# GroupNorm and linear attention over 16 images: the order of the work in one image's period is rebuilt

## The edit

The turn between images, the middle and the second half of the period are put in a new order on every engine. The second half's sums of image p come at the end of its own period, with the mean product of image p+1 among them; projections of the second half are issued in fours, with an output, two sums and an output behind each four. The first half's q is copied by VectorE and the second half's by ScalarE. The product with Wv goes to two column tiles of 256 columns in `ps_S`, the bias of v is the first term of it, and VK is copied out in four pieces, two by VectorE and two by ScalarE. In the prologue Wv and bv are loaded once part 5 (of parts 0 to 7) of image 0 has landed. `BY_ACT` is empty, so everything under `by_act` does nothing.

```diff
-    SLOTS1 = G // 2
+    FOURS = G // 4
+    LEFT = 9
+    BY_ACT = ()
 # sync
+            sp.wait_ge(s_x[0][PARTS - 3], R * 16)
             sp.dma_start(Wv_nat, Wv.rearrange("(o p) c -> p o c", p=P)).then_inc(s_wv, 16)
             sp.dma_start(bv_all[:, :], bv...).then_inc(s_small, 16)
 # gpsimd
+            nc.gpsimd.tensor_scalar(bv_all[:, :], bv_all[:, :], all_n[:, 0:1], 1.0, ALU.mult, ALU.mult)
                 if not first:
-                    for g in range(0, 6):
+                    for g in range(0, 7):
                         residual(p - 1, g)
 # scalar, in order of a period
+                    vk_copies(p - 1)
                     mean_taken(p, 1); variance_taken(p, 1); ...
                     bias_taken(p)
+                    ksum_taken(p)
                     k_out(p, 0, 0)
-                    ksum_taken(p)
                     k_out(p, 0, 1)
-                    q_out(p, 0)
                     kT_taken(p, 0, 0)
...
                     kT_taken(p, 0, 1)
+                    k_out(p, 1, 0)
+                    k_out(p, 1, 1)
+                    kT_taken(p, 1, 0)
                     mean_taken(p + 1, 0)
+                    kT_taken(p, 1, 1)
+                    q_out(p)
                     variance_taken(p + 1, 0)
 # tensor
             def product_vk(p):
-                pe.wait_ge(s_SC, p + 1)
+                pe.wait_ge(s_krows, p + 1)
+                for b in range(2):
+                    nc.tensor.matmul(ps_S[b * D:(b + 1) * D, 0:C // 2], ksum_rows[:, b * D:(b + 1) * D],
+                                     bv_all[:, b * C // 2:(b + 1) * C // 2], start=True, stop=False,
+                                     tile_position=(0, b * D))
                 for t in range(CC):
-                    last = nc.tensor.matmul(ps_ring[:, 1, :], SC[:, t, :], WvT[:, t, :], start=(t == 0),
-                                            stop=(t == CC - 1))
+                    pe.wait_ge(s_SC, p * CC + t + 1)
+                    for b in range(2):
+                        last = nc.tensor.matmul(ps_S[b * D:(b + 1) * D, 0:C // 2], SC[:, t, b * D:(b + 1) * D],
+                                                WvT[:, t, b * C // 2:(b + 1) * C // 2], start=False,
+                                                stop=(t == CC - 1), tile_position=(0, b * D))
 # the period
-                if not first:
-                    transpose_k(p - 1, 1, 0)
-                    for i in range(EACH):
-                        sum_pair(p - 1, 1, i)
-                        if i == 1:
-                            transpose_k(p - 1, 1, 1)
                 project(p, 0, 0); transpose_sum(p - 1); project(p, 0, 1); project(p, 0, 2); product_vk(p - 1)
-                mean_product(p, 1)
                 project(p, 0, 3)
                 for u in range(SLOTS0):
-                        for g in range(EARLY + 2 * u, EARLY + 2 * u + 2):
-                            project(p, 0, g)
                         output(p - 1, u)
                         if u == 0:
+                            mean_product(p, 1)
+                        if u == 1:
                             variance_product(p, 1)
                         if u == 4:
                             channel_product(p)
-                bias_product(p)
+                        if u == 5:
+                            bias_product(p)
+                        for g in range(EARLY + 2 * u, EARLY + 2 * u + 2):
+                            project(p, 0, g)
+                ksum_product(p)
                 output(p - 1, SLOTS0)
-                ksum_product(p)
                 transpose_k(p, 0, 0)
-                output(p - 1, SLOTS0 + 1)
-                for v in range(SLOTS1):
-                        for g in range(2 * v, 2 * v + 2):
+                for v in range(FOURS):
+                        for g in range(4 * v, 4 * v + 4):
                             project(p, 1, g)
-                        output(p - 1, G - SLOTS1 + v)
-                        sum_pair(p, 0, v)
+                        output(p - 1, SLOTS0 + 1 + 2 * v)
                         if v == 0:
                             transpose_k(p, 0, 1)
-                        if v == 5:
-                            mean_product(p + 1, 0)
-                        if v == 6:
-                            variance_product(p + 1, 0)
+                        sum_pair(p, 0, 2 * v)
+                        sum_pair(p, 0, 2 * v + 1)
+                        output(p - 1, SLOTS0 + 2 + 2 * v)
+                transpose_k(p, 1, 0)
+                sum_pair(p, 1, 0); sum_pair(p, 1, 1)
+                output(p - 1, G - 1)
+                mean_product(p + 1, 0)
+                sum_pair(p, 1, 2)
+                transpose_k(p, 1, 1)
+                sum_pair(p, 1, 3) ... sum_pair(p, 1, 5)
+                variance_product(p + 1, 0)
+                sum_pair(p, 1, 6); sum_pair(p, 1, 7)
 # vector, the period
-                    for i in range(XTS, EACH):
-                        transpose_pair(p - 1, 1, i)
-                    for g in range(LEFT, LEFT + 2):
-                        statistics(p, g)
+                    statistics(p, LEFT)
                     normalise_sum(p - 1)
-                    for g in range(LEFT + 2, G):
+                    for g in range(LEFT + 1, G - 1):
                         statistics(p, g)
-                    vk_taken(p - 1)
+                    vk_copies(p - 1)
+                    statistics(p, G - 1)
                 for u in range(SLOTS0):
                         result(p - 1, u)
                         transpose_ahead(p, u)          # u < 3
+                    q_out(p)
                     result(p - 1, SLOTS0)
...
+                for v in range(FOURS):
+                        result(p - 1, SLOTS0 + 1 + 2 * v)
+                        statistics(p + 1, 2 * v)
+                        result(p - 1, SLOTS0 + 2 + 2 * v)
+                        transpose_ahead(p, XTS + 2 * v)
+                        transpose_ahead(p, XTS + 2 * v + 1)
+                        statistics(p + 1, 2 * v + 1)
+                    transpose_ahead(p, EACH + XTS)
+                    result(p - 1, G - 1)
+                    for i in range(EACH + XTS + 1, 2 * EACH):
+                        transpose_ahead(p, i)
+                    for g in range(G // 2, LEFT):
+                        statistics(p + 1, g)
```

More of the change, by code:

```diff
@@ L42, in bass_groupnorm_linear_attention @@
     KTS = 3
-    LOAD_LAG = 1
     PART = 2
@@ L170, in bass_groupnorm_linear_attention @@
         misc_uses(("mean", 0, 0), ("var", 0, 0))
[L171 to L176, removed]
+        for p in range(IMAGES):
+            misc_uses(("mean", p, 1), ("var", p, 1), ("chan", p), ("bias", p), ("ksum", p))
+            misc_uses(("kT", p, 0, 0), ("kT", p, 0, 1), ("kT", p, 1, 0))
             if p + 1 < IMAGES:
-                misc_uses(("mean", p + 1, 0), ("var", p + 1, 0))
+                misc_uses(("mean", p + 1, 0))
+            misc_uses(("kT", p, 1, 1))
+            if p + 1 < IMAGES:
+                misc_uses(("var", p + 1, 0))
         def at_least(eng, s, value):
@@ L200, in out_banks, with by_act, acts_before, ring_free @@
             return ps_ring[:, :, :]
+        def by_act(p, g):
+            return p < IMAGES - 1 and g in BY_ACT
+        def acts_before(p, g):
+            return min(p, IMAGES - 1) * len(BY_ACT) + sum(by_act(p, k) for k in range(g))
+        def ring_free(eng, p, g):
+            if by_act(p, g):
+                eng.wait_ge(s_tmp, acts_before(p, g + 1))
+            else:
+                eng.wait_ge(s_done, p * G + g + 1 - acts_before(p, g + 1))
+        def results_done(eng, p, c):
+            eng.wait_ge(s_done, p * G + (c + 1) * PART - acts_before(p, (c + 1) * PART))
+            at_least(eng, s_sum, acts_before(p, (c + 1) * PART))
         def out_depth(p):
@@ L329, in residual, with add_taken @@
                                         ALU.mult, ALU.add).then_inc(s_res, 1)
+            def add_taken(p, g):
+                pool.wait_ge(s_res, p * G + g + 1)
+                pool.wait_ge(s_tmp, acts_before(p, g + 1))
+                xs = X[p % 2][:, g, :]
+                nc.gpsimd.tensor_tensor(xs, k_rows[:, :, :].rearrange("p i m -> p (i m)"), xs, ALU.add)\
+                    .then_inc(s_sum, 1)
             def ksum_times_beta(p):
@@ L351, in _ @@
                 if not first:
-                    for g in range(6, 11):
+                    for g in range(7, 12):
                         residual(p - 1, g)
@@ L356, in _ @@
                 if not first:
-                    for g in range(11, G):
+                    for g in range(12, G):
                         residual(p - 1, g)
+                    for g in range(G):
+                        if by_act(p - 1, g):
+                            add_taken(p - 1, g)
                 if p + 1 < IMAGES:
@@ L418, in k_out @@
                         act.wait_ge(s_misc, MISC[(*before, FILLS - 1)] + 1)
+                    if h and p > 0:
```

(105 more changed lines are left out.)

92 lines of the change are left out of this document (44 added, 48 removed).

## The program it belongs to

```python
def _gn(v, G=32, eps=1e-5):          # group norm, 16 channels a group
    ...
    return ((g - m) / jnp.sqrt(s + eps)).reshape(v.shape)

def _L0_conv_ref(x, Wq, bq, Wk, bk, Wv, bv, gamma):
    q = einsum('bcn,dc->bdn', xf, Wq) + bq      # D = 64, C = 512, n = 4096
    k = einsum('bcn,dc->bdn', xf, Wk) + bk
    v = einsum('bcn,oc->bon', xf, Wv) + bv
    vk = einsum('bcn,bdn->bcd', v, k)
    out = einsum('bcd,bdn->bcn', vk, q)
    return gamma * out + x

x = x + _L0_conv_ref(_gn(x), ...)    # x: (16, 512, 64, 64) float32
```

## The kernel as it stood

| | before |
|---|---|
| median of 3 runs | 1419.72 us (1418.86 to 1420.25) |
| the profiled execution: its time, its span | 1421.16 us, 1419.4 us |
| TensorE matmul busy | 1250.4 us (88%) |
| VectorE busy | 946.8 us (67%) |
| GpSimd busy | 540.1 us (38%) |
| ScalarE busy | 273.7 us (19%) |
| mean granted TensorE clock | 0.94 |
| `project` L580 | 547.2 us busy |
| `output` L634 | 287.4 us busy |
| `sum_pair` L604 | 271.6 us busy |
| `result` L771, one | 1224 ns |
| transposes of x L748, one | 1227 ns |
| k copies L421, one | 1110 ns |
| q copies L426, one | 1963 ns |
| TensorE's wait for the group sums, L544 <- L740 | 74.0 us in 17 waits, longest 19.6 |
| TensorE's wait for the k copies, L591 <- L421 | 37.4 us in 31 waits |

### Profiler output for the unedited kernel

One profiled execution on the slowest core, in us unless ns is written; L12 is line 12 of the kernel. 1 busy time (PEld: TensorE's weight loads), 2 busy tenths in 40 slices (PEclk: granted clock), 3 DMA queues, 4 the chain that ended last, 5 costly groups with the idle time before them and its releaser, 6 DMA issues.

```text
span 1419.4 us, 24709 instructions
## 1 busy us (share of the span) xinstructions
PE 1250.4 (88%) x10100; PEld 422.5 (30%) x10100; DVE 946.8 (67%) x1152; ACT 273.7 (19%) x550; POOL 540.1 (38%) x956
## 2 busy tenths in 40 slices
PE   0689899899998989899899998989899898998996
PEld 0333233232332323233232332323233232323321
DVE  4356766767767576766757767576776757776555
ACT  3211122120221201122120122212122120122210
POOL 1215245161623515244261624515244261524513
PEclk9789999999999999999999999999899999999998
DMA  9821857849486684847848496684848748495436
GB/s 249 211 60 52 275 149 211 248 118 285 119 251 195 181 246 120 273 131 237 238 121 277 115 268 171 200 246 119 268 119 254 222 128 269 124 276 154 125 113 238
DMA packets 83169, 271.66 MB, mean 191 GB/s; under 512 B 16752, under 2 KB 16752, under 8 KB 83056
## 3 DMA queue, kind: packets, MB, share of 16 engines
q1 hardware_dynamic: 42096, 135.82, 36.4%
q10 hardware_dynamic: 40960, 134.25, 28.9%
HBM read 135.79 MB, written 134.22 MB: 190 GB/s over the span
## 4 chain that ended last, share of the span: by engine, by line
PE 74%; DVE 15%; issue 3%; ACT 3%; DMA 2%; SPq 1%; ACTq 0%; POOL 0%; DVEq 0%
PE ps_p L580 36%; PE ps_ring L634 19%; PE ps_S L604 9%; DVE xT L748 8%; PE ps_ring L621 4%; DVE bn L735 4%; DVE X L771 4%; DMA bv_all<-in_L_conv_bv_dram 2%; PE ps_misc L591 2%; ACT k_rows L421 2%; PE ps_ring L614 1%; PE ps_misc L550 1%; PE ps_misc L544 1%; ACT q_rows L426 1%; SPq L219 0%
## 5 line engine op out<-in xcount | busy, mean ns | idle before, releaser
L580 PE MATMUL ps_p<-X,W_fold 32*128 32x512 f32 x4096 | 547.2, 651 | 3.8 <-POOL W_fold L307 3.0
L771 DVE TENSOR_TENSOR X<-ps_ring,X 128x1024 f32<-128x1024 f32 x246 | 301.2, 1224 | 366.5 <-PE ps_ring L634 366.5
L328 POOL TENSOR_SCALAR X<-X,scale_a,beta 128x1024 f32<-128x1024 f32 x256 | 302.7, 1202 | 167.2 <-issue 167.2
L748 DVE STREAM_TRANSPOSE xT<-X 128x1024 f32<-128x1024 f32 x256 | 309.2, 1227 | 37.9 <-PE ps_S L604 37.8
L735 DVE BATCH_NORM_STATS2 bn<-X 128x6 f32<-128x512 f32 x512 | 316.0, 669 | 20.8 <-DMA X<-in_x_dram 13.3
L634 PE MATMUL ps_ring<-q_rows,VK 64*32 64x512 f32 x3936 | 287.4, 643 | 9.7 <-DVE X L771 8.8
L604 PE MATMUL ps_S<-xT,kT 128*64 128x512 f32 x1024 | 271.6, 621 | 14.4 <-ACT kT L434 11.0
L580 PEld LDWEIGHTS ps_p<-X,W_fold 32*128 32x128 f32 x4096 | 196.4, 196 | 265.0 <-issue 243.3
L283 POOL TENSOR_SCALAR e<-bn 128x32 f32<-128x32 f32 x32 | 7.3, 228 | 452.4 <-ACT neg_mean L368 452.4
L604 PEld LDWEIGHTS ps_S<-xT,kT 128*64 128x64 f32 x1024 | 53.7, 137 | 211.3 <-issue 141.2
L634 PEld LDWEIGHTS ps_ring<-q_rows,VK 64*32 64x32 f32 x3936 | 45.6, 108 | 192.2 <-issue 113.0
(11 more groups left out here) (70 smaller groups left out, 400.3 us busy)
## 6 DMA issues: line engine op xcount, KB each, us to landing
X<-in_x_dram SPq DMA_DIRECT2D x496, 256.0 KB, 5.1
out_dram<-X ACTq DMA_DIRECT2D x496, 256.0 KB, 4.4
X<-in_x_dram ACTq DMA_DIRECT2D x16, 256.0 KB, 12.0
out_dram<-X SPq DMA_DIRECT2D x16, 256.0 KB, 5.1
X<-in_L_conv_Wv_dram SPq DMA_DIRECT2D x1, 1024.0 KB, 27.1
bv_all<-in_L_conv_bv_dram SPq DMA_DIRECT2D x1, 256.0 KB, 27.6
X<-in_L_conv_Wq_dram SPq DMA_DIRECT2D x1, 128.0 KB, 3.9
X<-in_L_conv_Wk_dram SPq DMA_DIRECT2D x1, 128.0 KB, 6.1
```

The source lines that it names most:

```text
L328: nc.gpsimd.tensor_scalar(xs, xs, scale_a1[p % 2][:, g:g + 1], beta[p % 2][:, g:g + 1], ALU.mult, ALU.add).then_inc(s_res, 1)
L580: mm = nc.tensor.matmul(ps_p[:, r, :], W_fold[r * Q:(r + 1) * Q, g, :], X[p % 2][r * Q:(r + 1) * Q, g, h * TN:(h + 1) * TN], start=(g == 0 ...
L748: nc.vector.transpose(xT[n % XTS][:, :, :].rearrange("p e (g j) -> p e g j", j=Q), xs)\
L771: nc.vector.tensor_tensor(y, out_banks(p, g), y, ALU.add).then_inc(s_done, 1)
```

## On the chip

Run time went down by 4.1%.

The kernel after the change takes 1361.32 us, median of 4 runs (1359.7 to 1363.3), against 1419.85 us before. The ratio is 0.9589, 95% interval 0.9573 to 0.9606: 58.5 us faster. The profiled execution took 1361.69 us, its span is 1360.0 us, and the mean granted TensorE clock rose from 0.94 to 0.961.

What follows compares the result with a forecast made beforehand. TensorE, busy 88% of the span, was taken to bound the kernel. Per period 6.1 + 2.7 - 2.1 - 1.1 - 1.0 = 4.6 us, taken as 3.0, times 15: 45 us, so 1375 us, range 1345 to 1402.

Steps and rivals of the forecast that it cites:

- The wait for the group sums: Mean product's 3.20 us wait for the next image's group sums, plus 2.9 us slow work behind it: 6.1 us a period removed.
- The middle of the period: Wait for ScalarE's k copies (1.87 us) and its slow follow-up shrink as VectorE copies q: about 2.7 us a period saved.
- The end of the period: Between last projections and last sum, VectorE has about 12.9 us against TensorE's 11.4: 2.1 us a period more lost.
- The turn: Five statistics stand ahead of VectorE's VK copy, so output 0 waits about 2 us: 1.1 us a period lost.
- The clock: Mean product after output 0 waits for the last statistics, and the gaps cost clock again: 1.0 us a period lost.
- The product with Wv: At the turn, this TensorE product falls from 3.63 us to some 2.4 us.
- an allowance of 1.6: Cut from the summed 4.6 us a period to the 3.0 us taken, for gaps the prediction did not see.

## Looking back

### Why the direction was right, and which terms were mis-sized

One period was read in detail, 602 to 687 us of the trace before and 590 to 672 us of the trace after; means are over the 14 or 15 periods or turns from the first turn on.

**The main cause.** The change is faster because TensorE no longer stands still for long, and no longer runs at a slow clock behind that, between the first output of an image and its last; the time won there holds work that used to lie outside. Before, it waited 3.20 us in each period for the group sums of the next image, and slow work behind the wait cost 1.6 to 3.1 us, 2.1 on average. Now about 5 us more work lies between output 0 and the last output, in 60.2 instead of 60.8 us, and the way from there to the next output 0 fell from 23.4 to 20.8 us. With the mean product alone put back to where it must wait, the changed kernel took 1420.6 us against 1361.3. That this is also the time of the kernel before is chance: the wait put back is 4.75 us and not 3.20, and other parts of the change count too. With the first half's q copied by ScalarE again the kernel took 1409.7 us, and with the second half in twos again 1387.3 us. Each price was measured with the rest of the change in place, so the three need not sum to the gain; they sum to 134 us, against 58.5 us won. The change also costs something: a new standstill of 2.5 to 4.6 us in each turn, with a slow clock behind it. The slow clock is a part of the gain: the same projections, outputs and sums (4096, 3936 and 1024 matmuls) kept TensorE busy for 1062.6 us instead of 1106.2. How these 43.6 us divide between clock and grouping was not measured.

**The wait for the group sums, 6.1 us a period forecast: right in kind, too large.** The forecast was 3.20 us of wait and 2.9 us of slow work behind it. The wait fell to 0.52 us and did not vanish. The slow work went, but its price was read from one of the costliest periods: over 14 periods it is 1.6 to 3.1 us with the mean product counted in, 2.1 on average. That makes 4.8 us. With the mean product put back, the kernel lost 3.95 us a period net, as the wait at the turn is then only 2.5 us.

**The middle of the period, 2.7 us forecast: right in kind, 2.2 us by the traces.** From the last projection of the first half to the first of the second passed 9.06 us before (650.55 to 659.61); less the bias product (1.05) and the two outputs (2.04) that moved, 6.0 us. Now it is 3.8 us (632.00 to 635.78). The wait for k itself hardly changed (1.71 against 1.87 us), but the slow work behind it is gone. That VectorE copies q meanwhile is what counts: with q by ScalarE a wait of 1.36 us comes back, and in 10 of 15 periods the slow clock with it.

**The end of the period, 2.1 us lost forecast: right.** From the last projection to projection 0 of the next image it takes 17.71 us (580.54 to 598.25) instead of 12.81, and it holds two outputs and one sum more (3.04 us), so 1.9 us were lost; 0.6 us of that are the two small products of the statistics, which used to stand before it. The working behind the forecast has a slip: two results, seven transposes and one statistic of VectorE are 12.2 us by the durations of the kernel before, and not 12.9.

**The turn, 1.1 us lost forecast: this step failed.** The prediction had output 0 wait about 2 us, from the count of five statistics of 1.18 us ahead of the VK copies. It waits 3.92 us in the period read in detail and 3.2 us on average: from projection 0 to output 0 pass 11.46 us there against 8.7, so 2.8 us were lost, and 2.0 us on average. A part of the error is size: without any wait for data the statistics and the copies make output 0 wait 2.5 us. What was left out is where the data of those statistics come from. Groups 14 and 15 of the new image lie where the last part of the finished image lay; its store lands at 600.2, the load at 607.4, and VectorE stands idle for 1.35 us before statistics 14. Over the 15 turns this idle time is 0 to 2.0 us, 0.6 on average. With the copies put ahead of statistics 14 the kernel took 1346.2 us; no more came back, since the mean product behind output 0 then waits 1.6 us or more for statistics 14 and 15, in 4 of the 15 turns also for their load.

**The clock, 1.0 us lost forecast: mis-sized, and its meaning missed.** Behind the 3.92 us wait, output 0 and the next two projections take 0.87 and 1.58 us more than at full speed, and the mean product 0.2: 2.65 us. Over the turns it is 1.6 to 3.1 us, 2.4 on average. The granted clock there is 0.50 (609.7 to 613.0 us), its lower level, 1.2 GHz instead of 2.4, after TensorE had stood still. The Trainium skill says the same of such loops (TensorE: Matmul & The Clock Gate, "HAM oscillation — how this bites in real kernels"): a wait that comes back every round can send the clock down in every round. The traces here agree: in the kernel after it fell in all 15 turns, behind waits of 2.5 to 4.6 us. The length of the wait alone doesn't settle it: with the product with Wv in one tile it fell in one turn behind a wait of 1.71 us and stayed up in another behind one of 2.03 us.

**The product with Wv, 3.63 to 2.4 us forecast: the duration was right (2.31 us), but it is a loss.** It made the standstill longer. With the product back in one tile, 2.2 us longer on TensorE, the kernel took 1344.9 us; with the two tiles kept and 2.2 us of useless products put in, 1346.5 us. The mean granted clock was 0.985 and 0.986 in these, against 0.961, and the time lost from output 0 to the product of the variances fell from 2.4 to 1.1 us a turn on average in both.

**Left out: the grouping.** Four projections in a row take 3.65 us on the chain where two times two take 3.86, and two sums 1.87 where two single ones take 2.02. By these rows it is 1.44 us a period, or 22 us; with the second half in twos again the kernel was 26 us slower, at a mean granted clock of 0.952 against 0.961.

**The sum.** The forecast of 3.0 us a period (4.6 us less an allowance of 1.6) hit 3.16 us by luck, through errors that cancel: in the period read in detail the turn and its clock cost 3.3 us more than forecast, and on average 2.3 us more; the wait for the group sums gave 1.3 us less on average; and the grouping gave 1.4 us that was not in the sum. The prediction stopped at 45 us as it counted only the periods; 11.3 us more came from the first image (8.6) and the end (2.7), by the spans of the two profiled executions. How much of the 8.6 us is due to the later load of Wv, and how much to the new order, was not tried.

### What to carry to other kernels

Judge an idle stretch by what the clock does behind it: here a wait of 1.4 us that was added at the wrong place cost about 3 us a period, and a saving of 2.2 us of work inside a wait cost 16 us in all. Read the price of slow work from all periods of the trace, not from one: here it was 1.6 to 3.1 us behind the same wait of 3.20 us. Before a reordering is costed, follow each instruction ahead of the critical one back to its data, through the store and the reload of the buffer that it reads. If a standstill can't be removed, moving other useful work into it is worth its own time and the clock's.

### What the runs showed of the hardware that was not expected

Useless matmuls made a kernel faster by 15 us of 1361, with the mean granted clock up from 0.961 to 0.986. Where the clock falls in some turns only, the runs scatter: the kernel with one column tile, in whose profiled execution it fell in 4 of 15 turns, took 1339.5 to 1358.7 us with clocks of 0.990 to 0.978, where the kernel after took 1359.7 to 1363.3 us at 0.960 to 0.964. And, in these traces, changes between kinds of matmul have a price: issued in fours or twos without a change between, the matmuls saved 0.2 us for four projections (3.65 against 3.86 us) and 0.15 us for two sums (1.87 against 2.02 us).
